# Prologue of a graph-convolution kernel: two clearings move from GpSimd to VectorE, one self-connection group and the weight scaling move ahead of the last early rows, and the first indices are loaded apart

### What is the reference?

```python
h = jnp.maximum(_layernorm(x, axis=-1), 0.0)
# per-irrep linear maps (fctp), each times node_attr
s0, s1 = fctp(h0, h1, node_attr, W_sc0, W_sc1)        # self connection
y0, y1 = fctp(h0, h1, node_attr, W_l10, W_l11)        # what neighbours see
w = silu(edge_len @ W_fc1 / sqrt(10)) @ W_fc2 / sqrt(100)      # 53125 x 128
x0s, x1s = y0[edge_src], y1[edge_src]                 # gather by source
edge_features = [w1*x0s*ea0, w4*dot(x1s, ea1)/sqrt(3), (w2*x0s) x ea1, w3*x1s*ea0]
agg = segment_sum(edge_features, edge_dst) / sqrt(16)
z0, z1 = fctp(agg0, agg1, node_attr, W_l20, W_l21)
out = x + sin(pi/8) * (s0, s1) + cos(pi/8) * (z0, z1)
```

### What was edited?

The clearing of `out_sb[:, 0:LEAD]` and of one part of `agg` goes from GpSimd to VectorE, the part of `agg` cut in two halves that stand between the statistics of the three batches. The self connection's group 0 is mapped after the transposes of the first early quad, group 1 after those of the third; group 0's add and the scaling of the aggregate weights stand between the statistics of the third and the fourth early quad. The first 16 columns of the indices are loaded alone, and the others after the three loads of `x`; GpSimd's early gathers wait for the first load (`s_idx_first`), ScalarE's staging waits, as before, for `s_idx`, which is now that of the later load. Group 0 has the PSUM bank that group 1 uses too, so the group order of banks is written out.

```diff
--- before.py
+++ after.py
@@ -58,7 +58,7 @@
 DIR = NK - 1
 SUMS = slice((DIR - 1) * WIN, 2 * DIR * WIN)
 AHEAD = 7
-AGG_CUTS = (0, 24, 50, 76, 94)
+AGG_CUTS = (0, 24, 50, 76, 85, 94)
 LN_EPS = 1e-5
 LEN_CUTS = (0, 2, 6, 10)
 STD_AT = 3
@@ -85,7 +85,7 @@
 COLS = CHUNKS + EARLY * TQ
 COL_BATCHES = BATCHES + [(CHUNKS + q * TQ, TQ) for q in range(EARLY)]
 COL_GROUPS = GROUPS + [(CHUNKS + q * TQ, TQ) for q in range(EARLY)]
-assert (len(GROUPS) - 2) % 3 == 2
+assert len(GROUPS) == 7
 
 BATCH_OF = [next(i for i, (b, m) in enumerate(COL_BATCHES) if b <= c < b + m) for c, _ in COL_GROUPS]
 
@@ -178,13 +178,14 @@
         last_ps = [flush_ps, w_ps[0]]
         iota_ps = win_ps[:, 0:WIN]
         y_ps = w_ps + agg_ps
-        self_ps = [flush_ps, win_ps, agg_ps[1]]
+        self_ps = [flush_ps] + [flush_ps, win_ps, agg_ps[1]] * 2
 
 
         s_x = [sem(f"s_x{i}") for i in range(len(BATCHES))]
         s_first = sem("s_first")
         s_const = sem("s_const")
         s_fc = sem("s_fc")
+        s_idx_first = sem("s_idx_first")
         s_idx = sem("s_idx")
         s_dst = sem("s_dst")
         s_dq = sem("s_dq")
@@ -213,6 +214,7 @@
         s_self = sem("s_self")
         s_skip = sem("s_skip")
         s_wscaled = sem("s_wscaled")
+        s_rel = sem("s_rel")
         s_iota = sem("s_iota")
 
         idx_staged = sem("idx_staged")
@@ -281,11 +283,13 @@
                 sp.dma_start(len_sb[:, cols], lengths[:, cols]).then_inc(s_len if i else s_len_first, 16)
 
             sp.sem_inc(s_out, 16)
-            sp.dma_start(idx_sb[:, :], src_idx).then_inc(s_idx, 16)
+            first = EARLY * TQ
+            sp.dma_start(idx_sb[:, 0:first], src_idx[:, 0:first]).then_inc(s_idx_first, 16)
             load_x(0)
             sp.dma_start(c_sb[:, 0:C_FIRST], consts[:, 0:C_FIRST]).then_inc(s_first, 16)
             load_x(1)
             load_x(2)
+            sp.dma_start(idx_sb[:, first:], src_idx[:, first:]).then_inc(s_idx, 16)
             sp.dma_start(c_sb[:, C_FIRST:], consts[:, C_FIRST:]).then_inc(s_const, 16)
             sp.dma_start(dq_sb[:, :], dst_quads).then_inc(s_dq, 16)
             sp.dma_start(dst_sb[:, :], dst_tiles).then_inc(s_dst, 16)
@@ -326,15 +330,13 @@
             nc.gpsimd.memset(blank[:, :, :], 0.0).then_inc(s_blank, 1)
             clear_agg(nc.gpsimd, 0)
 
-            pool.wait_ge(s_idx, 16)
+            pool.wait_ge(s_idx_first, 16)
             for q in range(EARLY):
                 for t in range(TQ):
                     pool.indirect_dma_start(
                         y_src[:, q, t, :], None, x[:, :],
                         bass.IndirectOffsetOnAxis(idx_sb[:, q * TQ + t:q * TQ + t + 1], 0),
                     ).then_inc(gathered[q], 16)
-            nc.gpsimd.memset(out_sb[:, 0:LEAD, :], 0.0).then_inc(s_blank, 1)
-            clear_agg(nc.gpsimd, 3)
 
             def gather(j, step):
 
@@ -426,7 +428,7 @@
                     nc.scalar.preload_act_table(ACT.Silu)
                     act.wait_ge(fc1_done, 1)
                     silu(0)
-            clear_agg(nc.scalar, 4)
+            clear_agg(nc.scalar, 5)
             act.wait_ge(s_rounds, 1)
             rounds = nc.scalar.value_load(rounds_sb[0:1, 0:1], min_val=1, max_val=NP)
             with nc.scalar.Fori(0, rounds) as r:
@@ -495,8 +497,12 @@
             dve.sem_inc(y_free, BODY + SLOTS - EARLY)
             dve.sem_inc(summed, 1)
             nb, ng = len(BATCHES), len(GROUPS)
-            for i in range(nb):
-                statistics(i)
+            statistics(0)
+            nc.vector.memset(out_sb[:, 0:LEAD, :], 0.0).then_inc(s_blank, 1)
+            clear_agg(nc.vector, 3)
+            statistics(1)
+            clear_agg(nc.vector, 4)
+            statistics(2)
             variances(0, CHUNKS)
             dve.wait_ge(s_const, 16)
 
@@ -537,8 +543,24 @@
             nc.vector.tensor_scalar(again[:, :], complete[:, :], float(FIRST_PAIR), None,
                                     ALU.add).then_inc(s_again, 1)
 
-            for q in range(2, EARLY):
-                statistics(nb + q)
+            def skip(g):
+
+                c, n = GROUPS[g]
+                dve.wait_ge(s_self, g + 1)
+                for k in range(n):
+                    last = nc.vector.scalar_tensor_tensor(
+                        x_sb[:, c + k, :], self_ps[g][:, k * P:(k + 1) * P], y_scale[:, c + k:c + k + 1],
+                        x_sb[:, c + k, :], ALU.mult, ALU.add)
+                last.then_inc(s_skip, 1)
+
+            statistics(nb + 2)
+            skip(0)
+            nc.vector.tensor_scalar(w_sb[:, W_AGG:W_DOT], w_sb[:, W_AGG:W_DOT], C_AGG, None, ALU.mult)
+            for lo, hi, scale in ((0, 32, C_AGG), (32, 64, C_DOT), (64, 128, C_DOT)):
+                last = nc.vector.tensor_scalar(w_sb[lo:hi, W_DOT:], w_sb[lo:hi, W_DOT:], scale, None,
+                                               ALU.mult)
+            last.then_inc(s_wscaled, 1)
+            statistics(nb + 3)
             variances(CHUNKS, EARLY * TQ)
 
             dve.wait_ge(s_dst, 16)
@@ -552,11 +574,7 @@
 
             link(nc.vector.tensor_scalar(dst_rel[:, 0:TILES], dst_rel[:, 0:TILES], float(WIN), None,
                                          ALU.add))
-            nc.vector.tensor_scalar(w_sb[:, W_AGG:W_DOT], w_sb[:, W_AGG:W_DOT], C_AGG, None, ALU.mult)
-            for lo, hi, scale in ((0, 32, C_AGG), (32, 64, C_DOT), (64, 128, C_DOT)):
-                last = nc.vector.tensor_scalar(w_sb[lo:hi, W_DOT:], w_sb[lo:hi, W_DOT:], scale, None,
-                                               ALU.mult)
-            last.then_inc(s_wscaled, 1)
+            dve.sem_inc(s_rel, 1)
 
             def build_sel(col, i, places):
 
@@ -582,22 +600,14 @@
             rounds = nc.vector.value_load(rounds_sb[0:1, 0:1], min_val=1, max_val=NP)
 
 
-            for g, (c, n) in enumerate(GROUPS):
-                dve.wait_ge(s_self, g + 1)
-                ps = self_ps[g % 3]
-                for k in range(n):
-                    last = nc.vector.scalar_tensor_tensor(
-                        x_sb[:, c + k, :], ps[:, k * P:(k + 1) * P], y_scale[:, c + k:c + k + 1],
-                        x_sb[:, c + k, :], ALU.mult, ALU.add)
-                last.then_inc(s_skip, 1)
-                if g == len(GROUPS) - 2:
-
-                    dve.wait_ge(s_skip, g + 1)
-                    nc.vector.memset(agg_ps[1][:, SUMS], 0.0).then_inc(agg_done, 1)
+            for g in range(1, len(GROUPS)):
+                skip(g)
+            dve.wait_ge(s_skip, len(GROUPS))
+            nc.vector.memset(agg_ps[1][:, SUMS], 0.0).then_inc(agg_done, 1)
 
             nc.vector.tensor_copy(iota_ps, iota).then_inc(s_iota, 1)
             dve.wait_ge(s_iota, 1)
-            dve.wait_ge(s_zero, 5)
+            dve.wait_ge(s_zero, 6)
             dve.wait_ge(s_early, EARLY)
 
             def add_sums(base, i, step):
@@ -749,23 +759,29 @@
             def self_maps(g):
 
                 c, n = GROUPS[g]
+                if g == 0:
+                    pe.wait_ge(s_wscaled, 1)
                 if g == 1:
+                    pe.wait_ge(s_skip, 1)
+                if g == 2:
                     pe.wait_ge(s_wscaled, 2)
-                if g == 2:
+                    pe.wait_ge(s_rel, 1)
+                if g == 3:
                     pe.wait_ge(s_early, 1)
-                if g >= 3:
+                if g >= 4:
                     pe.wait_ge(s_skip, g - 2)
                 for k in range(n):
-                    last = nc.tensor.matmul(self_ps[g % 3][:, k * P:(k + 1) * P], h_t[:, c + k, :],
+                    last = nc.tensor.matmul(self_ps[g][:, k * P:(k + 1) * P], h_t[:, c + k, :],
                                             w_sb[:, W_SELF:W_SELF + P], start=True, stop=True)
                 last.then_inc(s_self, 1)
 
 
-            pe.wait_ge(s_wscaled, 1)
             for g in range(len(GROUPS), ng):
                 transposes(g)
-                if g >= ng - 2:
-                    self_maps(g - (ng - 2))
+                if g == len(GROUPS):
+                    self_maps(0)
+                if g == len(GROUPS) + 2:
+                    self_maps(1)
                 maps(g)
 
             def fc1(col, group, i):
```

### Where does the old version spend its time?

One profiled execution on the slowest core, in us unless ns is written; L12 is line 12 of the kernel. 1 busy time (PEld: TensorE's weight loads), 2 busy tenths in 40 slices (PEclk: granted clock), 3 DMA queues, 4 the chain that ended last, 5 costly groups with the idle time before them and its releaser, 6 DMA issues.

```text
span 543.5 us, 10831 instructions
## 1 busy us (share of the span) xinstructions
PE 451.3 (83%) x3141; PEld 367.3 (68%) x3141; DVE 361.3 (66%) x1042; ACT 110.1 (20%) x286; POOL 399.6 (74%) x424
## 2 busy tenths in 40 slices
PE   7888999999978878788787788777877877887885
PEld 6776888888866666666666666666765765665674
DVE  6887778787775576566566665765665665665663
ACT  6881111111111111111111111111111111111110
POOL 7777777777777777777777777777777777777770
PEclk8997999999999999999999999999999999999998
DMA  9992222222212222222112222212122212112110
GB/s 242 232 228 55 52 62 53 63 53 63 53 52 60 52 53 63 53 53 63 51 50 63 53 53 63 53 50 61 53 53 63 53 53 62 49 53 63 53 50 24
DMA packets 25006, 37.10 MB, mean 68 GB/s; under 512 B 7213, under 2 KB 17581, under 8 KB 24757
## 3 DMA queue, kind: packets, MB, share of 16 engines
q0 software_dynamic: 13312, 27.30, 19.5%
q1 hardware_dynamic: 11685, 9.69, 6.6%
HBM read 33.49 MB, written 3.47 MB: 68 GB/s over the span
## 4 chain that ended last, share of the span: by engine, by line
POOL 55%; PE 19%; issue 19%; DMA 2%; DVE 2%; POOLq 1%; DVEq 0%; SPq 0%
POOL y_src L346 53%; PE agg_ps L828 5%; PE agg_ps L833 4%; PE w_ps L777 4%; PE fc_ps L772 4%; POOL y_src L332 3%; DMA y_src<-x_dram,idx_sb 1%; PE flush_ps L811 1%; DMA y_src<-y_table,idx_now 1%; POOLq L343 1%; DMA idx_sb<-src_idx_dram 1%; POOLq L341 0%; PE win_ps L759 0%; PE flush_ps L806 0%; PE agg_ps L759 0%
## 5 line engine op out<-in xcount | busy, mean ns | idle before, releaser
L346 POOL DMA_INDIRECT y_src<-y_table,idx_now x400 | 379.0, 948 | 123.8 <-issue 119.5
L828 PEld LDWEIGHTS agg_ps<-sel,prod 128*128 128x128 f32 x832 | 104.0, 193 | 157.1 <-issue 156.3
L828 PE MATMUL agg_ps<-sel,prod 128*128 128x126 f32 x832 | 117.2, 284 | 78.8 <-DVE prod L675 78.7
L672 DVE TENSOR_TENSOR prod<-w_ps,y_src 128x256 f32<-128x256 f32 x104 | 44.1, 424 | 153.1 <-DMA y_src<-y_table,idx_now 126.6
L564 DVE SCALAR_TENSOR_TENSOR sel<-win_ps,dst_rel,ea_sb 128x168 f32<-128x168 f32 x416 | 134.4, 385 | 5.7
L419 ACT ACTIVATE h_sb<-fc_ps 100x512 f32<-100x512 f32 x105 | 62.7, 598 | 341.3 <-PE fc_ps L772 341.3
L777 PE MATMUL w_ps<-c_sb,h_sb 100*128 100x128 f32 x840 | 113.4, 278 | 2.1 <-DVE out_sb L589 2.1
L833 PE MATMUL agg_ps<-sel,prod 128*128 128x126 f32 x832 | 111.6, 278 | 0.0
L772 PE MATMUL fc_ps<-len_sb,fc_sb 80*100 (+1 forms) x212 | 109.0, 595 | 0.0
L777 PEld LDWEIGHTS w_ps<-c_sb,h_sb 100*128 100x128 f32 x840 | 103.2, 193 | 2.8 <-issue 2.6
L833 PEld LDWEIGHTS agg_ps<-sel,prod 128*128 128x128 f32 x832 | 103.0, 195 | 0.0
(11 more groups left out here) (92 smaller groups left out, 157.8 us busy)
## 6 DMA issues: line engine op xcount, KB each, us to landing
y_src<-y_table,idx_now POOLq DMA_INDIRECT x400, 2.5
len_sb<-lengths_dram SPq DMA_DIRECT2D x3, 640.0 KB, 12.9
out_dram<-out_sb SPq DMA_DIRECT2D x14, 128.0 KB, 1.9
y_table<-xn SPq DMA_DIRECT2D x6, 256.0 KB, 3.4
ea_sb<-edge_at_dram SPq DMA_DIRECT2D x1, 840.0 KB, 7.7
out_sb<-x_dram SPq DMA_DIRECT2D x1, 832.0 KB, 8.4
out_sb<-x_dram SPq DMA_DIRECT2D x1, 512.0 KB, 5.3
c_sb<-consts_dram SPq DMA_DIRECT2D x1, 375.0 KB, 9.2
```

Of the source, the lines that this page charges most:

```text
L346: pool.indirect_dma_start(y_src[:, slot, t, 0:FEAT], None, y_table[:, :], bass.IndirectOffsetOnAxis(idx_now[:, slot, t:t + 1], 0),).then_i ...
L672: nc.vector.tensor_tensor(pr[:, :, :, 0, :], w[:, :, 0:2, :], y[:, :, 0:1, :].to_broadcast([P, TQ, 2, MUL]), ALU.mult)
L828: nc.tensor.matmul(agg_ps[i][:, 0:DIR * WIN], prod[:, i, t, 0, :], sel[:, i, t, 1:NK, :].rearrange("p k n -> p (k n)"), start=(t == 0), st ...
```

### How fast was the old version?

| before | us |
|---|---|
| median of 3 runs (543.86 to 546.1) | 544.31 |
| the profiled execution: its own time | 545.35 |
| its span in the trace | 543.5 |
| GpSimd busy in the span | 399.6 (74%) |
| TensorE busy | 451.3 (83%) |
| VectorE busy | 361.3 (66%) |
| chain of waits that ended last: GpSimd, TensorE, issue | 55%, 19%, 19% |
| 400 gathers from the table, each 0.948 busy; time between gathers in all (issue) | 379.0; 119.5 |
| first gather from the table starts at | 27.64 |
| last gather from the table in the chain: starts at, then its transfer | 526.70; 527.95 |
| first index load (222 KB): issue to landing | 2.8 |
| clearing 3328 elements a partition on VectorE | 2.83 |
| GpSimd's two clearings that the change moves (384 and 2304 elements) | 0.43 and 2.03, at 23.70 to 26.09 |

### Faster or slower?

New time over old: 1.0033, so close to no change.

The changed kernel takes 546.81 us (median of 14 runs, 545.32 to 549.16) where the kernel before, run beside it, takes 545.12 us (14 runs, 543.34 to 547.11). The ratio is 1.0033, with a 95% interval of 1.0018 to 1.0048: a little slower. Beside a later experiment the same changed kernel gave 546.07 us and a ratio of 1.0009, interval 0.9989 to 1.0029. The two intervals overlap between 1.0018 and 1.0029.

What follows compares the result with a forecast made beforehand. GpSimd's 400 table gathers, about 500 of 543.5 us, were taken to set the end; a table 1.5 us later less 1.0 us of staging waits made +0.5 us, giving 544.8 us, range 542.6 to 546.6.

Steps and rivals of the forecast that it cites:

- taking two clearings from GpSimd (2.46 us) only lengthens GpSimd's wait for the table: GpSimd before its first table gather: free at 26.09 us, it already waits 1.5 us for the table's stores.
- they are free on VectorE: VectorE's prologue: clearings of about 2.3 us fit idle 2.15 and 1.69 us ahead of the second and third statistics.
- the change holds up ScalarE: ScalarE's prologue: staging waits for the later index load until about 11.2 us, making ScalarE about 2 us late.
- delays the table by about 1.5 us: End of prologue: last table product, 22.08 us before, comes about 1.5 us later, and with it table and first gather.
- about 1 us of the 2.2 us of waits for staged indices comes back: GpSimd's row of gathers: earlier consumers and a later GpSimd remove about 1 us of 2.2 us staging waits.
- the loop starts 1 to 2 us earlier: Consumers' path: they start 1 to 2 us earlier as weight scaling of 1.2 us and one add leave it.
- +1.5 and -1.0: Whole kernel: later table and first gather +1.5 us, fewer staging waits -1.0 us, sum +0.5 us.
- The strongest case named for the other side: Prologue and gathers: staging hides in ScalarE's idle time, x lands 0.6 us earlier, staging waits nearly vanish; 541.5 us; faster 0.08.
- Its other part: GpSimd's gathers, in the case for a faster kernel: nearly all staging waits, 2.2 us, vanish.

### Why was the prediction wrong?

Two executions of the changed kernel were traced: the one of the result (the first trace) and one of a later repeat (the second).

1. It said that taking two clearings from GpSimd (2.46 us) only lengthens GpSimd's wait for the table, and that they are free on VectorE. That is right: the wait grew from 1.5 to 5.8 us, and the statistics between which the clearings now stand began 0.12 and 0.35 us earlier than before.

2. It said that the change holds up ScalarE: the staging of indices, ahead of its first centring, must now wait for the later index load, which delays the table by about 1.5 us. The mechanism is right, and it is the main cause of the measured loss. ScalarE was idle for 6.80 us, its first centring moved from 5.52 to 12.11 us, and the first gather from the table from 27.64 to 29.25 us (30.05 in the second trace). With only the staging and its wait moved behind the last relu of the nodes the kernel took 545.01 us beside 546.07 for the change on the same chip, 1.53 us less by the means (95% interval 0.5 to 2.6). With the first load widened to hold what ScalarE stages, and ScalarE waiting for that load, it took 544.80 us, 0.9980 of the kernel before (0.9954 to 1.0005). That the 1.5 us came out as 1.61 is partly luck: the last table product was 2.98 us later, twice the forecast, and the last store then landed in 2.7 us instead of 4.1. In the second trace the product was 1.98 us later, that store took 4.5 us, and the first gather was 2.41 us later.

3. It said that about 1 us of the 2.2 us of waits for staged indices comes back, as the loop starts 1 to 2 us earlier and GpSimd itself later. This is the step that failed. In the first trace the row of 400 gathers (start of the first to start of the last) became 0.35 us longer instead of 1.0 shorter. The term was too large from the start: the 2.2 us are five waits, four of them about the 0.30 us that pass between any two gathers, so that only the 0.65 us of one could come back. And the loop did not start earlier: it started at 48.02 us in the first trace and at 45.30 in the second, against 44.33 before. The forecast charged ScalarE's delay to the table alone and left it out of the consumers' path; but the same engine, in the same order, centres and relus the early rows. Their last relu, before and in the first trace:

```profile
30.52 0.60 ACT L386 ACTIVATE y_src<-fc_ps 128x512 f32<-128x512 f32 x1 [0.31 <-PE fc_ps L720]
```

```profile
33.38 0.60 ACT L388 ACTIVATE y_src<-fc_ps 128x512 f32<-128x512 f32 x1 [0.31 <-PE fc_ps L730]
```

VectorE's first product of the loop, before, in the first trace and in the second, one after the other:

```profile
44.33 0.42 DVE L672 TENSOR_TENSOR prod<-w_ps,y_src 128x256 f32<-128x256 f32 x1 [1.26 <-PE w_ps L777]
```

```profile
48.02 0.42 DVE L682 TENSOR_TENSOR prod<-w_ps,y_src 128x256 f32<-128x256 f32 x1 [1.26 <-issue]
```

```profile
45.30 0.42 DVE L682 TENSOR_TENSOR prod<-w_ps,y_src 128x256 f32<-128x256 f32 x1 [1.26 <-issue]
```

Without ScalarE's wait the loop does start earlier, as forecast: at 43.08 us with the wider first load, 43.12 with the whole index load first. With only the staging moved it starts at 44.39, no earlier than before: there VectorE waited 1.34 us for another load ahead of the table's scaling, and the last early relu came at 31.37.

4. In the first trace TensorE's clock adds to it. TensorE waited for ScalarE's last early relu, then for another 0.59 us, and ran its next matmuls at the lower level: a mean granted clock of 0.66 from 35 to 40 us, against 1.00 in the kernel before and in the second trace of the change. The first two rows below are the first trace, the last two the second, in the timeline of TensorE:

```profile
35.77 1.74 PE L788 MATMUL fc_ps<-len_sb,fc_sb 80*100 80x512 f32 x2 [0.59 <-issue]
37.30 1.92 PE L774 MATMUL win_ps<-c_sb,h_t 128*128 128x128 f32 x8
```

```profile
34.71 1.07 PE L788 MATMUL fc_ps<-len_sb,fc_sb 80*100 80x512 f32 x2 [0.59 <-issue]
35.62 1.06 PE L774 MATMUL win_ps<-c_sb,h_t 128*128 128x128 f32 x8
```

The same 0.59 us stands ahead of them in both, so that pause alone does not decide the clock; what does, the runs do not show. VectorE waited 2.81 us for these matmuls in the first trace and 1.15 in the second, which is about 1.7 of the 2.72 us between the two loop starts. The late loop freed the first slot late, and GpSimd, which had no such wait at that gather before, stood still for 1.44 us at 50.56. It came of both delays together: by an estimate from these rows the indices staged at 49.56 would without the lower clock have been staged near 47.9, ahead of the 49.42 at which GpSimd could go on.

5. The sum for the first trace: first gather +1.61, row of gathers +0.35 (500.66 less 500.31), what follows the start of the last gather -0.06, which is the +1.90 of the spans. The forecast had +1.5 and -1.0. In the second trace the row of gathers was 0.88 us shorter than before (499.43), though the loop started 0.97 us later: GpSimd itself started 2.41 us later, and none of its waits for indices was longer than 0.30 us; what follows the last gather was 1.03 us shorter, which gives +0.5 in the span. So the two executions lost their time at different steps, but the last gather started 1.96 and 1.53 us later than before (529.91 and 529.48 against 527.95), where the forecast's terms make 0.5. With ScalarE's wait out it started at 527.08 to 528.38.

6. It gave 544.8 us. Of the 2.0 us to 546.81, 0.8 is the kernel before, 545.12 over 14 runs against the 544.31 over three from which the forecast started; the other 1.2 us is the change, +1.69 in the medians instead of +0.5. In the traced execution that is nearly all the failed return (+0.35 instead of -1.0); how the other executions divide it is not known.

7. The strongest case named for the other side, that the late staging hides in ScalarE's idle time, came only in part: the first centring was 6.59 us later and the last relu of the nodes 2.98, so 3.6 us was hidden and the rest was not. Its other part, that nearly all of the 2.2 us of waits vanish, had the same 0.65 us to win.

What is not settled is the size of the loss: 1.0033 in one comparison, 1.0009 (0.9989 to 1.0029) in another, and 0.9996 (0.9973 to 1.0019) for the kernel before with the split of the load alone, whose first gather was 2.69 us later. That ScalarE's wait costs time is shown by moving that wait alone. Whether the rest of the change, with that wait out, is a gain is not: 0.9980 and 0.9979 in two forms, the second just clear of 1, and 0.9992 in a third.

### What carries over to other kernels?

When a load is split so that one engine can start earlier, look up every other waiter of its semaphore, and where in its engine's order each stands: here a 0.37 us copy of indices that nobody needed before 27 us held up centrings whose input was ready, for 6.8 us. A delay of an engine has to be followed along each path that the engine feeds, not only along the one that sets the end today. Work taken from an engine that next waits for something else gives nothing back until that other thing comes earlier too; here that was the table's seven stores. And before a wait is counted as time that can come back, what the engine spends between two instructions anyway has to be taken off it: here 0.30 us of each, which left 0.65 of 2.2 us.

### What did the runs show of the hardware?

The end of the kernel, from the start of the last gather, takes between 13.67 and 15.55 us for the same instructions in the seven traces. TensorE's work on the last quad runs at either clock level. The chain of waits of the changed kernel and of the kernel before with the index split alone (start us, us, what), one after the other:

```profile
534.78 2.05 PE agg_ps L844 x8
536.83 1.43 PE agg_ps L849 x8
```

```profile
534.89 1.13 PE agg_ps L831 x8
536.02 0.91 PE agg_ps L836 x8
```

The views by stretch, from 530 to 540 us (length, TensorE's busy time and instructions, mean granted clock, DMA share and GB/s), of the same two:

```profile
530.00:540.00 10.00, 7.00 (x37) 0.83 0.13 26
```

```profile
530.00:540.00 10.00, 7.34 (x52) 1.00 0.13 26
```

In the first the clock fell to the lower level, 1.2 GHz, for part of the stretch in which TensorE waits for the last gather and then works; in the second it stayed at the upper, 2.4 GHz. The last quad's sixteen matmuls took 3.48 us in one and 2.04 in the other, 1.44 us apart, nearly the 1.69 us by which the change moved the median. In the other five traces the mean clock of this stretch was 0.80 to 0.83. What decides between the levels the runs do not show. This is most of why the split alone, in its profiled execution, has a first gather 2.69 us late and a span only 0.5 us longer: its end is 1.88 us shorter than in the kernel before, where these sixteen matmuls took 3.61 us.
